# Order of GpSimd's residual sums, and an earlier start for one stream's expert rows, in a vision-language block with eight experts

## The chip, the cores and the metric

The kernel runs on one core of a Trainium2 chip. The metric is device time in microseconds of one execution, as the median of several. The core's engines work side by side, each through its own queue in order: TensorE (PE: matmuls; PEld: its weight loads), VectorE (DVE), ScalarE (ACT), GpSimd (POOL) and SyncE (SP), which issues most of the DMAs. They wait for each other by counting semaphores.

## The reference

Eight sequences of 192 tokens (64 image patches, 128 text tokens) of width 192, 1536 tokens in all, in float32:

```python
h = patches(x) @ W + b ; h = concat([h, txt])
h = h + attn_layer(layernorm(h))     # windowed softmax attention + linear attention + MLP
h = h + ffn_layer(layernorm(h))      # full causal attention, then the experts:

logits = x @ w_g                     # N x 8, N = 1536
_, topk_idx = top_k(logits, 2)       # first and second choice of each token
exp_mask = one_hot(topk_idx).transpose(1, 0, 2)               # all first choices, then all second
exp_rank = cumsum(exp_mask.reshape(2 * N, E), axis=0) - 1     # place in the expert's list
kept     = exp_mask * (exp_rank < cap)                        # cap = 480 rows for each expert
out[e]   = gelu(rows[e] @ fc_w[e] + fc_b[e]) @ pj_w[e] + pj_b[e]
y        = sum over kept choices of router_prob * out
```

What matters here: an expert's list takes every first choice before any second choice, in the order of the tokens. So a first choice's place depends only on the tokens ahead of it; a second choice's place depends on the count of all first choices.

## The kernel before

**Tiling.** The eight sequences are four pairs; a pair is three tiles of 128 tokens. Two streams, X and Y, each work through two pairs (turns u = 0 and u = 1): pair 0 is X's first, 1 is Y's first, 2 X's second, 3 Y's second. Each stream has a PSUM tensor of four banks (`ps_x`, `ps_y`) and its own SBUF buffers. The 63 steps of a turn (`turn_steps`) are woven by hand: the string `WOVEN` says which stream's next step follows, and `all_turns` walks it for each engine. So every engine has one fixed order, and an instruction that waits holds up all behind it on that engine.

**A norm.** DVE takes mean and variance (`ln`, L1005 and L1009), POOL makes the reciprocal root (`rstd`, L1348 and L1350), DVE writes the normalised tile with three `tensor_scalar`, one a tile (`lnx`, L1024, into `xhat`), PE turns it tile by tile (`turn` L510, `turn_packed` L516), and ACT scales it.

**POOL's residual sums.** In step `lnm` of the first layer, POOL follows `rstd("am")` with two sums over 128x576 into `h` (L1361, L1363; `a_lnm`). In step `ln2` of the second it follows `rstd("f2")` with the sum `hx_all = x2 + h` (L1371), then waits for `xhat` and copies it to `xh_all` (L1374; `f_ln2`). So the sums run while DVE is to write the three tiles of `xhat`. `xh_all` holds the rows that are scattered to the experts; its last column is the row's home, an identifier for token and choice.

**Routing.** The weave ends: x fproj, x ln2, y V, x ln2x, y fproj, y ln2, x x2T, y ln2x, x logit, y x2T, y logit. Pairs 0 and 1 are chosen, counted and ranked during turn 1 (`choose(0)`, `ranks(0)`, `find_slots(0)`), and their rows scattered there (`early_rows`). After the weave DVE runs `choose(1)` for pairs 2 and 3 at once (12 small instructions, L1153 to L1162), PE `ranks(1)` (12 small matmuls), and DVE `find_slots(1)` (14 small instructions, L1180 to L1206), which ends in the row numbers `sidx`. POOL then issues 12 indirect DMAs of 128 rows (L1379): three tiles of each of two pairs, all second choices, then all first choices. Between the two, DVE subtracts 1 from the home column (`first_ids`, L1211) once the second choices of the pair have been read.

**Experts.** SP waits for all scatters (semaphores `scattered0` to `scattered2`), reads the rows back (`rows_in`), and PE begins with `turn_rows(0, 0)`. Eight experts follow; then the rows come home, DVE weighs and adds them (L1303), and SP writes out.

Of the kernel before, what the change touches and what calls it, by code (L numbers as in the profile page):

```python
# [88 lines left out]
def build(nc, d, out):  # L89
    ctx = ExitStack()  # L90
    with ctx:
# [405 lines left out]
        def _(pe):  # L497
# [67 lines left out]

            def xT(c, u, g):
                if c.phase == 0:
                    if u == 0:
                        pe.wait_ge(ready, FILLS)
                        wait_loads("const")  # L570
                    if u == 1 and not first_to(c, ("f", "logit", 0)):
                        wait_loads("route")
                        ranks(0, c.ps)
# [205 lines left out]

            ranks(1, X.ps)  # L780

# [50 lines left out]

            pe.wait_ge(SEM["ranked"], 2)
            turn_rows(0, 0)
# [157 lines left out]
        def _(dve):  # L992
# [101 lines left out]
            def a_sST(c, u, g):  # L1094
                if u == 0 and g == 0:
                    dve.wait_ge(SEM["ld_keep"], LOADED["keep"])
                if u == 1 and g == 0 and not first_to(c, ("f", "logit", 0)):
                    first_ids(0, slice(0, STREAMS))
                need(dve, f"{c.n}_s_ST", u, g + 1)
# [42 lines left out]
            ids = xh_all[:, :, :, D]  # L1142
            desc_b = desc[:].unsqueeze(1).to_broadcast([P, AT_ONCE, EXPERTS])

            def per_expert(ap):
                return ap.unsqueeze(2).to_broadcast([P, AT_ONCE, EXPERTS])

            def choose(u):

                n = slice(AT_ONCE * u, AT_ONCE * (u + 1))  # L1150
                src = lg[:, n, :]
# [12 lines left out]

            def find_slots(u, ps):

                pairs = slice(STREAMS * u, STREAMS * (u + 1))
                flat = "p a t k e -> p (a t k) e"  # L1170
                wide = 2 * EXPERTS
                base = R.base[:].rearrange("p a k e -> p a (k e)")
                dve.wait_ge(SEM["rank_ps"], u + 1)
                if u == 0:
                    link(dve.memset(base[:, 0, :], 0.0))
                    link(dve.tensor_copy(R.off[:, 0, :], ebase[:]))
                    link(dve.tensor_scalar(R.off[:, 1, :], ebase[:], CAP - 1.0, None, ALU.add))
                for a in range(STREAMS):
                    p = STREAMS * u + a
                    link(dve.tensor_tensor(base[:, p + 1, :], base[:, p, :],  # L1180
                                           ps[:, 3, (TILES * STREAMS + a) * wide:(TILES * STREAMS + a + 1) * wide], ALU.add))
                if u == 1:
                    firsts = R.base[:, PAIRS, 0, :]
                    link(dve.tensor_tensor(R.base[:, pairs, 1, :], R.base[:, pairs, 1, :],
                                           firsts.unsqueeze(1).to_broadcast([P, STREAMS, EXPERTS]), ALU.add))
                    link(dve.tensor_tensor(R.off[:, 1, :], R.off[:, 1, :], firsts, ALU.add))
                dve.tensor_tensor(R.rank[:, pairs].rearrange("p a t k e -> p t a (k e)"),
                                  ps[:, 3, 0:TILES * STREAMS * wide].rearrange("p (t a n) -> p t a n", t=TILES, a=STREAMS),
                                  base[:, pairs, :].unsqueeze(1).to_broadcast([P, TILES, STREAMS, wide]), ALU.add)\
                   .then_inc(SEM["ranked"], 1)  # L1190
                dve.wait_ge(SEM["ranked"], u + 1)
                rank, kept, slotv = (b[:, pairs].rearrange(flat) for b in (R.rank, R.kept, R.slotv))
                slot, ks, dumpv, dumps, sidx = (b[:, pairs].rearrange("p a t k -> p (a t k)") for b in (R.slot, R.ks, R.dumpv, dump_id, R.sidx))
                link(dve.scalar_tensor_tensor(out=kept, in0=rank, scalar=float(CAP),
                                              in1=R.first[:, AT_ONCE * u:AT_ONCE * (u + 1), :, :].rearrange("p n k e -> p (n k) e"),
                                              op0=ALU.is_lt, op1=ALU.mult))
# [20 lines left out]
            def f_logit(c, u, g):
                need(dve, f"{c.n}_lg_ps", u)
                dve.tensor_copy(logits[:, pair(c, u), :, :], c.ps[:, 2, 0:TILES * EXPERTS]
                                .rearrange("p (t e) -> p t e", t=TILES)).then_inc(SEM[f"{c.n}_lg"], 1)  # L1220
                if u == 0 and not first_to(c, ("f", "logit", 0)):
                    dve.wait_ge(SEM["ld_route"], LOADED["route"])
                    dve.tensor_scalar(ids, home_id[:], 1.0, None, ALU.add).then_inc(SEM["ids"], 1)
                    for w in (X, Y):
                        need(dve, f"{w.n}_lg", 0)
                    choose(0)

# [41 lines left out]
            for j in range(1, 3):  # L1269
                first_ids(j, slice(STREAMS + j - 1, STREAMS + j))  # L1270

            def expert(u, j):
# [37 lines left out]
        def _(pool):  # L1310
# [42 lines left out]
            def a_lnm(c, u, g):  # L1353
# [185 lines left out]
```

## Time and profile before

| | us |
|---|---|
| median of 3 runs (668.84 to 676.16) | 674.32 |
| the profiled execution | 675.05 |
| its span, first to last instruction | 673.3 |
| TensorE's mean granted clock in it | 0.879 of full |
| PE busy | 557.0 |
| DVE busy | 300.5 |
| ACT busy | 179.8 |
| POOL busy | 132.6 |

Times in the rows below are from the start of the span. A row of the timeline gives the start, the busy time of a run of like instructions, their shapes and number, and in brackets how long the engine was idle before and what ended that. Rows of one run of instructions can overlap a little, since an engine's pipeline begins one before the last has ended. 1.65 us of the execution lie outside the span.

### The profile page before, as it was taken

The page shows a single profiled execution, that of the slowest core. Times are in us where ns is not written, and L with a number is a line of the kernel's source. Part 1 is how long each engine was busy: PE and PEld are TensorE (multiplying, and loading weights), DVE is VectorE, ACT ScalarE, POOL GpSimd, SP SyncE. Part 2 cuts the span into 40 slices and gives each one's busy share as a digit, 9 for nine tenths or more (in the row PEclk, how much of TensorE's full clock was granted, in tenths as well). Part 3 has the DMA queues.
Part 4 walks back from the last instruction along what each step waited for, and adds up shares of the span by engine and source line. Part 5 has one row for each costly group of instructions (what it writes and reads, how often), then busy time and mean ns, then how long its engine had stood idle before and what let it go on. Part 6 is the DMA issues. An engine that isn't in the chain of part 4 may idle for free.

```text
span 673.3 us, 11596 instructions
## 1 busy us (share of the span) xinstructions
PE 557.0 (83%) x4952; PEld 367.5 (55%) x4952; DVE 300.5 (45%) x770; ACT 179.8 (27%) x283; POOL 132.6 (20%) x203
## 2 busy tenths in 40 slices
PE   6897988699997869989888799887603999999980
PEld 5554555566654656545456467544601666666650
DVE  1466576743666456465485453656330111111104
ACT  1423431123333213134220224233100322222220
POOL 5100011421100133100024231001251222222230
PEclk9799996799999669699677799999655999999995
DMA  8690000000000000000000002400012244444206
GB/s 234 165 341 3 2 1 2 1 0 1 1 2 2 13 12 19 19 2 1 2 7 25 7 0 54 100 3 1 1 47 68 72 121 112 120 118 119 80 23 216
DMA packets 39314, 35.66 MB, mean 53 GB/s; under 512 B 12790, under 2 KB 33501, under 8 KB 39263
## 3 DMA queue, kind: packets, MB, share of 16 engines
q1 hardware_dynamic: 36574, 29.59, 15.7%
q0 software_dynamic: 2688, 5.33, 2.6%
q8 instruction: 39, 0.64, 0.4%
q14 instruction: 13, 0.10, 0.0%
HBM read 23.08 MB, written 11.82 MB: 52 GB/s over the span
## 4 chain that ended last, share of the span: by engine, by line
PE 70%; DVE 16%; ACT 5%; DMA 3%; issue 3%; POOL 2%; DVEq 0%; POOLq 0%; SPq 0%; ACTq 0%
PE ps_y L499 36%; PE ps_x L499 31%; DVE negm_y L1046 2%; DVE negm_x L1046 2%; PE ps_x L516 1%; DVE xhat_x L1024 1%; DVE work_y L1100 1%; DVE g_work_x L1303 1%; DVE xhat_y L1024 1%; DMA xb_rows<-xh_all,r_sidx 1%; DVE work_x L1100 1%; PE ps_y L510 1%; POOL xb_rows L1379 1%; PE ps_x L510 1%; DVE st_y L1005 1%
## 5 line engine op out<-in xcount | busy, mean ns | idle before, releaser
L1286 DVE TENSOR_TENSOR work_y<-ps_y,b_pj 120x192 f32<-120x192 f32 x32 | 11.4, 358 | 125.0 <-PE ps_y L499 125.0
L499 PE MATMUL ps_y<-work_y 16*64 16x64 f32 (+5 forms) x960 | 38.8, 322 | 4.2 <-ACT OT_y L906 3.0
L499 PE MATMUL ps_x<-work_x 16*64 16x64 f32 (+5 forms) x960 | 38.8, 321 | 2.3 <-ACT OT_x L906 1.5
L975 ACT ACTIVATE work_x<-ps_x,b_fc 128x480 f32<-128x480 f32 x32 | 19.4, 658 | 75.6 <-PE ps_x L499 75.6
L499 PEld LDWEIGHTS ps_y<-work_y 16*64 16x64 f32 (+3 forms) x960 | 25.4, 164 | 22.0 <-issue 14.6
L499 PEld LDWEIGHTS ps_x<-work_x 16*64 16x64 f32 (+3 forms) x960 | 25.5, 164 | 19.5 <-issue 16.1
L1402 POOL TENSOR_TENSOR OT_x<-OT_x,rec_x 128x384 f32<-128x384 f32 x6 | 6.0, 995 | 151.2 <-DVE rec_x L1071 151.2
L1434 POOL DMA_INDIRECT home_rows<-work_y,home x32 | 32.0, 1001 | 8.5 <-issue 8.5
L499 PE MATMUL ps_y<-w_tok,work_x 128*120 128x192 f32 x192 | 32.0, 326 | 0.0
L499 PE MATMUL ps_y<-w_m,work_x 128*120 128x192 f32 x192 | 31.9, 326 | 0.0
L499 PEld LDWEIGHTS ps_y<-w_tok,work_x 128*120 128x120 f32 x192 | 31.0, 183 | 0.7 <-issue 0.7
L499 PEld LDWEIGHTS ps_y<-w_m,work_x 128*120 128x120 f32 x192 | 31.1, 183 | 0.0
L1379 POOL DMA_INDIRECT xb_rows<-xh_all,r_sidx x24 | 23.6, 985 | 32.2 <-DVE r_sidx L1206 19.1
L516 PE MATMUL ps_x<-identf,work_y 120*128 120x120 f32 x64 | 9.1, 290 | 24.6 <-DMA work_y<-xb_rows 24.6
L1432 POOL TENSOR_TENSOR pool_carrier<-eps 128x1 f32<-128x1 f32 x32 | 5.9, 186 | 101.0 <-DVE work_y L1286 100.3
L499 PE MATMUL ps_x<-g_work_y,w_fc 128*128 128x480 f32 (+1 forms) x64 | 24.2, 622 | 1.3 <-ACT g_work_y L933 1.3
L516 PEld LDWEIGHTS ps_x<-identf,work_y 120*128 120x128 f32 x64 | 7.2, 152 | 29.6 <-issue 29.6
L1348 POOL TENSOR_TENSOR ve_x<-mv_x,eps 128x3 f32<-128x3 f32 x10 | 1.9, 191 | 108.2 <-DVE mv_x L1009 108.2
L499 PE MATMUL ps_x<-g_work_y,w_m 128*128 128x480 f32 (+1 forms) x64 | 22.6, 597 | 0.0
L499 PE MATMUL ps_y<-work_y,V_y 64*32 64x192 f32 (+1 forms) x384 | 17.4, 376 | 5.2 <-DVE work_y L1100 3.5
L898 ACT ACTIVATE work_x<-ps_x 128x1792 f32<-128x1792 f32 x8 | 13.3, 1665 | 30.8 <-PE ps_x L499 30.8
L1066 DVE STREAM_TRANSPOSE rec_x<-OT_x 128x384 f32<-128x384 f32 x18 | 10.3, 574 | 25.0 <-ACT OT_x L844 14.3
(291 smaller groups left out, 1121.7 us busy)
## 6 DMA issues: line engine op xcount, KB each, us to landing
xb_rows<-hx_all SPq DMA_DIRECT2D x10, 289.5 KB, 5.9
work_y<-xb_rows SPq DMA_DIRECT2D x8, 361.9 KB, 5.7
home_rows<-hx_all SPq DMA_DIRECT2D x8, 288.0 KB, 5.9
w_m<-e_pj_dram SPq DMA_DIRECT2D x4, 576.0 KB, 4.5
w_tok<-e_pj_dram SPq DMA_DIRECT2D x4, 576.0 KB, 3.9
w_fc<-e_fc_dram SPq DMA_DIRECT2D x8, 144.0 KB, 2.3
w_m<-e_fc_dram SPq DMA_DIRECT2D x8, 144.0 KB, 2.3
work_x<-home_rows SPq DMA_DIRECT2D x2, 576.0 KB, 4.9
```

Of the source, the lines that this page charges most:

```text
L499: return pe.matmul(out_, lhsT, rhs, start=start, stop=stop, skip_group_check=skip)
L510: last = pe.transpose(tile_cols(c.ps[0:HALF, s, 0:COLS], t), c.xhat[:, t, s * HALF:(s + 1) * HALF], identf[:])
L516: return [pe.transpose(ps[:, s, at], rows[:, s * P // 2:s * P // 2 + P], identf[0:n, 0:n]) for s in range(2)]
L898: act.activation(c.PT[g % 2][:], c.ps[:, :, 0:W_FULL], ACT.Exp).then_inc(SEM[f"{c.n}_P"], 1)
L975: act.activation(heT[:, m, :], ps[:, 0:CAP], ACT.Gelu, bias=b_fc[j][:, m:m + 1]).then_inc(SEM[n + "he"], 1)
L1024: dve.tensor_scalar(c.norms[name].dst(t), c.norms[name].src(t), c.mv[:, t, 0:1], rs[:, t:t + 1], ALU.subtract, ALU.mult).then_inc(SEM[f"{c ...
L1046: dve.tensor_reduce(c.negm[:, 1:3, :, HD + g].rearrange("p t h -> p h t"), c.ps[:, :, IMG:W_Q].rearrange("p h (t k) -> p h t k", t=2), AX, ...
L1066: dve.transpose(c.rec[:], o).then_inc(SEM[f"{n}_div"], 1)
L1100: dve.tensor_tensor(c.PT[g % 2][:], c.ps[:, :, 0:W_FULL], keep01[:].unsqueeze(1).to_broadcast([P, GH, W_FULL]), ALU.mult)\
L1286: dve.tensor_tensor(ob[j][:, t, :], Y.ps[0:SLOTS, 2 + t % 2, 0:D], b_pj[j][0:SLOTS, :], ALU.add)\
L1379: pool.indirect_dma_start(out=xb_dram, out_offset=bass.IndirectOffsetOnAxis(ap=R.sidx[:, p, t, k:k + 1], axis=0), in_=xh_all[:, p, t, :], ...
L1434: pool.indirect_dma_start(out=home_dram, out_offset=bass.IndirectOffsetOnAxis(ap=home[j][:, t:t + 1], axis=0), in_=ob[j][:, t, :], in_offs ...
```

## The change

1. **POOL's order.** In `a_lnm`, POOL waits for the three tiles of `xhat` before its two sums. In `f_ln2` it copies `xhat` to `xh_all` first and does the sum `hx_all` after it.
2. **Pair 2 alone, ahead of pair 3.** `choose` takes a slice of pairs. In turn 1, DVE runs `choose` for pair 2 directly after copying X's logits. PE runs `ranks` for pair 2 (into bank 3 of `ps_x`) ahead of Y's last logit matmuls. DVE then finds the rows of pair 2's **first** choices alone (`find_first_choices`, 10 small instructions), ahead of its copy of Y's logits.
3. **The rest.** After the weave: `choose` for pair 3, `ranks` for pair 3 (into `ps_y`), and `find_rest` (14 small instructions to the last row numbers): both choices of pair 3, and the second choices of pair 2.
4. **POOL's scatters.** Pair 2's first choices as soon as their numbers are there; pair 3's first choices; then the second choices of both. The home column of pairs 2 and 3 starts at the first choice's value and has 1 added between (`other_ids`), which DVE now does before it works out the weights.

```diff
-            def ranks(u, ps):
-                pe.wait_ge(SEM["fbcast"], u + 1)
-                chosen = R.fb[:, STREAMS * u:STREAMS * (u + 1), :, :, :].rearrange("p a t k e -> p t a (k e)")
-                wide = STREAMS * 2 * EXPERTS
+            def ranks(i, pairs, ps):
+                pe.wait_ge(SEM["fbcast"], i + 1)
+                chosen = R.fb[:, pairs, :, :, :].rearrange("p a t k e -> p t a (k e)")
+                wide = (pairs.stop - pairs.start) * 2 * EXPERTS
...
             def f_logit(c, u, g):                       # PE
+                if u == 1 and c.index == 1:
+                    ranks(1, slice(STREAMS, STREAMS + 1), X.ps)
                 need(pe, f"{c.n}_scaled", nth(SCALED_X, "f2", u))
...
-            ranks(1, X.ps)
+            ranks(2, slice(PAIRS - 1, PAIRS), Y.ps)
...
+            def find_first_choices(ps):
+                p = STREAMS
+                dve.wait_ge(SEM["rank_ps"], 2)
+                link(dve.tensor_tensor(base[:, p + 1, :], base[:, p, :], totals(ps, 0, 1), ALU.add))
+                ranked(1, slice(p, p + 1), ps)
+                rank, kept, slotv = (b[:, p, :, 0, :] for b in (R.rank, R.kept, R.slotv))
...
+                dve.tensor_copy(sidx, dumpv).then_inc(SEM["slots"], 1)
+
+            def find_rest(ps):
+                p, pairs = PAIRS - 1, slice(STREAMS, PAIRS)
+                dve.wait_ge(SEM["rank_ps"], 3)
+                link(dve.tensor_tensor(base[:, p + 1, :], base[:, p, :], totals(ps, 0, 1), ALU.add))
+                ranked(2, slice(p, PAIRS), ps)
...
+                places(pairs)
+                dve.tensor_copy(R.sidx[:, p], R.dumpv[:, p]).then_inc(SEM["slots"], 1)
+                dve.tensor_copy(R.sidx[:, STREAMS, :, 1], R.dumpv[:, STREAMS, :, 1]).then_inc(SEM["slots"], 1)
...
             def f_logit(c, u, g):                       # DVE
+                if u == 1 and c.index == 1:
+                    find_first_choices(X.ps)
                 need(dve, f"{c.n}_lg_ps", u)
                 dve.tensor_copy(logits[:, pair(c, u), :, :], c.ps[:, 2, 0:TILES * EXPERTS]
                                 .rearrange("p (t e) -> p t e", t=TILES)).then_inc(SEM[f"{c.n}_lg"], 1)
...
+                if u == 1 and c.index == 0:
+                    need(dve, "x_lg", 1)
+                    choose(slice(STREAMS, STREAMS + 1))
...
-            choose(1)
+            choose(slice(PAIRS - 1, PAIRS))
             dve.tensor_tensor(R.dm[:], R.m[:, 1, :], R.m[:, 0, :], ALU.subtract).then_inc(SEM["dm"], 1)
-            find_slots(1, X.ps)
+            find_rest(Y.ps)
+            for j in range(1, 3):
+                other_ids(j, slice(STREAMS + j - 1, STREAMS + j), 1.0)
...
             def a_lnm(c, u, g):                         # POOL
...
                 need(pool, f"{c.n}_x2", 2 * u)
+                need(pool, f"{c.n}_ln_out", norm_use("am", u))
                 pool.tensor_tensor(c.h[:], c.x2[:], c.h[:], ALU.add).then_inc(SEM[f"{c.n}_hx2"], 1)
...
             def f_ln2(c, u, g):
                 rstd("f2")(c, u, g)
+                need(pool, f"{c.n}_ln_out", norm_use("f2", u))
+                apart(pool)
+                pool.tensor_copy(xh_all[:, pair(c, u), :, 0:D], c.xhat[:]).then_inc(SEM[f"{c.n}_xh"], 1)
                 need(pool, f"{c.n}_x2", 2 * u + 1)
                 pool.wait_ge(SEM["zfill"], ZFILL)
                 apart(pool)
                 pool.tensor_tensor(hx_all[:, pair(c, u), :, :], c.x2[:], c.h[:], ALU.add).then_inc(SEM[f"{c.n}_hx"], 1)
-                need(pool, f"{c.n}_ln_out", norm_use("f2", u))
-                apart(pool)
-                pool.tensor_copy(xh_all[:, pair(c, u), :, 0:D], c.xhat[:]).then_inc(SEM[f"{c.n}_xh"], 1)
...
-            pool.wait_ge(SEM["slots"], 2)
-            for k in (1, 0):
-                for n in range(AT_ONCE, NT):
-                    j = n // TILES - 1
-                    if k == 0:
-                        pool.wait_ge(scat[j], 16 * TILES)
-                        pool.wait_ge(SEM["ids"], 2 + j)
-                    scatter(n, k, j)
+            def pair_rows(p, k):
+                for n in range(TILES * p, TILES * (p + 1)):
+                    scatter(n, k, p - 1)
+
+            need(pool, "x_xh", 1)
+            pool.wait_ge(SEM["slots"], 2)
+            pair_rows(2, 0)
+            need(pool, "y_xh", 1)
+            pool.wait_ge(SEM["slots"], 4)
+            pair_rows(3, 0)
+            pool.wait_ge(SEM["ids"], 3)
+            pair_rows(2, 1)
+            pool.wait_ge(SEM["ids"], 4)
+            pair_rows(3, 1)
```

## Rows read from the trace of the kernel before

**Rows 1.** The page: the chain that ended last, its shares by engine
```profile
PE 70%; DVE 16%; ACT 5%; DMA 3%; issue 3%; POOL 2%; DVEq 0%; POOLq 0%; SPq 0%; ACTq 0%
```

**Rows 2.** DVE's groups by form: busy us and mean ns of one, then idle before
```profile
L1024 DVE TENSOR_SCALAR xhat_y<-x_y,mv_y,rs_y 128x192 f32<-128x192 f32 x12 | 10.5, 926 | 4.2 <-POOL rs_y L1350 4.2
L1024 DVE TENSOR_SCALAR xhat_x<-x_x,mv_x,rs_x 128x192 f32<-128x192 f32 x12 | 7.6, 686 | 2.5 <-POOL rs_x L1350 2.5
```

**Rows 3.** Timeline of POOL and DVE around step lnm (two places)
```profile
373.97 1.40 POOL L1363 TENSOR_TENSOR h_x<-h_x,b_m 128x576 f32<-128x576 f32 x1
...
372.55 3.22 DVE L1024 TENSOR_SCALAR xhat_x<-x_x,mv_x,rs_x 128x192 f32<-128x192 f32 x3 [1.27 <-POOL rs_x L1350]
...
130.50 2.50 DVE L1024 TENSOR_SCALAR xhat_x<-x_x,mv_x,rs_x 128x192 f32<-128x192 f32 x3 [1.24 <-POOL rs_x L1350]
```

**Rows 4.** Timeline of POOL and DVE around step ln2 (three places)
```profile
468.59 1.40 POOL L1371 TENSOR_TENSOR hx_all<-x_x,h_x 128x576 f32<-128x576 f32 x1
...
468.94 1.46 DVE L1074 TENSOR_TENSOR OT_y<-OT_y,rec_y 128x384 f32<-128x384 f32 x1
470.33 0.95 DVE L1024 TENSOR_SCALAR xhat_x<-x_x,mv_x,rs_x 128x192 f32<-128x192 f32 x3
...
460.61 0.56 DVE L1074 TENSOR_TENSOR OT_x<-OT_x,rec_x 128x384 f32<-128x384 f32 x1
...
479.22 2.02 DVE L1024 TENSOR_SCALAR xhat_y<-x_y,mv_y,rs_y 128x192 f32<-128x192 f32 x3 [1.27 <-POOL rs_y L1350]
...
481.31 0.67 POOL L1374 COPY xh_all<-xhat_y 128x576 f32<-128x576 f32 x1 [0.76 <-DVE xhat_y L1024]
```

**Rows 5.** Timeline of PE at steps mT and x2T: idle before each
```profile
133.05 0.44 PE L516 MATMUL ps_x<-identf,xhat_x 128*128 128x128 f32 x2 [1.04 <-DVE xhat_x L1024]
...
150.59 0.41 PE L516 MATMUL ps_y<-identf,xhat_y 128*128 128x128 f32 x2 [0.60 <-DVE xhat_y L1024]
151.98 0.73 PE L516 MATMUL ps_y<-identf,xhat_y 128*128 128x128 f32 x4 [0.98 <-DVE xhat_y L1024]
```

**Rows 6.** Timeline of DVE and POOL, linear attention: an instruction beside one of POOL's
```profile
337.31 0.56 DVE L1084 TENSOR_SCALAR g_work_y<-ps_y 128x384 f32<-128x384 f32 x1
...
337.36 1.00 POOL L1402 TENSOR_TENSOR OT_x<-OT_x,rec_x 128x384 f32<-128x384 f32 x1 [9.45 <-DVE rec_x L1071]
...
337.90 0.87 DVE L1087 SCALAR_TENSOR_TENSOR work_y<-g_work_y 128x384 f32<-128x384 f32 x1
...
339.87 0.56 DVE L1087 SCALAR_TENSOR_TENSOR work_y<-g_work_y 128x384 f32<-128x384 f32 x1
```

**Rows 7.** Timeline from Y's logits to the first expert: PE, DVE, POOL
```profile
483.15 2.73 PE L499 MATMUL ps_y<-w_g,xnT_y 96*128 96x8 f32 x12 [0.76 <-ACT xnT_y L853]
...
486.20 0.20 DVE L1153 TENSOR_REDUCE r_m<-logits 128x6 f32<-128x48 f32 x1
...
489.12 0.42 PE L499 MATMUL ps_x<-r_fb,order 128*128 128x32 bf16 x9 [3.24 <-DVE r_fb L1162]
...
489.66 0.38 DVE L1180 TENSOR_TENSOR r_base<-r_base,ps_x 128x16 f32<-128x16 f32 x2 [0.52 <-PE ps_x L499]
...
492.82 0.17 DVE L1206 CAST r_sidx<-r_dumpv 128x12 int32<-128x12 f32 x1
...
493.79 1.06 POOL L1379 DMA_INDIRECT xb_rows<-xh_all,r_sidx  x1 [11.82 <-DVE r_sidx L1206]
...
507.80 0.96 POOL L1379 DMA_INDIRECT xb_rows<-xh_all,r_sidx  x1 [0.30 <-DMA xb_rows<-xh_all,r_sidx]
...
514.24 1.83 PE L516 MATMUL ps_x<-identf,work_y 120*128 120x120 f32 x8 [24.62 <-DMA work_y<-xb_rows]
```

**Rows 8.** Windows: us, busy PE, PEld, DVE, ACT, POOL; granted clock; DMA share, GB/s
```profile
135.00:138.00 3.00, 3.00 (x6) 1.31 (x8) 1.25 (x3) 1.01 (x1) 0.44 (x1) 0.51 0.00 0
...
375.00:378.00 3.00, 1.25 (x5) 0.90 (x6) 1.88 (x9) 1.79 (x3) 1.28 (x3) 0.81 0.00 0
378.00:381.00 3.00, 3.00 (x6) 1.18 (x6) 1.25 (x3) 0.73 (x1) 0.13 (x1) 0.50 0.02 5
```

More of the change, by code:

```diff
@@ L572, in xT @@
                         wait_loads("route")
-                        ranks(0, c.ps)
+                        ranks(0, slice(0, STREAMS), c.ps)
                     if u == 0 and first_to(c, ("a", "xT", 0)):
@@ L1142, in _, with choose, per_expert @@
             ids = xh_all[:, :, :, D]
[L1143 to L1150, printed above, removed]
+            def choose(pairs):
+                n = slice(TILES * pairs.start, TILES * pairs.stop)
+                tiles = n.stop - n.start
+                desc_b = desc[:].unsqueeze(1).to_broadcast([P, tiles, EXPERTS])
+                def per_expert(ap):
+                    return ap.unsqueeze(2).to_broadcast([P, tiles, EXPERTS])
                 src = lg[:, n, :]
@@ L1163, in choose @@
                    .then_inc(SEM["fbcast"], 1)
-            def find_slots(u, ps):
-                pairs = slice(STREAMS * u, STREAMS * (u + 1))
-                flat = "p a t k e -> p (a t k) e"
[L1171 to L1191, printed above, removed]
@@ new lines, in _, with totals, ranked @@
+            WIDE = 2 * EXPERTS
+            base = R.base[:].rearrange("p a k e -> p a (k e)")
+            def totals(ps, a, of):
+                at = (TILES * of + a) * WIDE
+                return ps[:, 3, at:at + WIDE]
+            def ranked(i, pairs, ps):
+                of = pairs.stop - pairs.start
+                dve.tensor_tensor(R.rank[:, pairs].rearrange("p a t k e -> p t a (k e)"),
+                                  ps[:, 3, 0:TILES * of * WIDE].rearrange("p (t a n) -> p t a n", t=TILES, a=of),
+                                  base[:, pairs, :].unsqueeze(1).to_broadcast([P, TILES, of, WIDE]), ALU.add)\
+                   .then_inc(SEM["ranked"], 1)
+                dve.wait_ge(SEM["ranked"], i + 1)
@@ new lines, in find_first_turn @@
+            def find_first_turn(ps):
+                dve.wait_ge(SEM["rank_ps"], 1)
+                link(dve.memset(base[:, 0, :], 0.0))
+                link(dve.tensor_copy(R.off[:, 0, :], ebase[:]))
+                link(dve.tensor_scalar(R.off[:, 1, :], ebase[:], CAP - 1.0, None, ALU.add))
+                for p in range(STREAMS):
+                    link(dve.tensor_tensor(base[:, p + 1, :], base[:, p, :], totals(ps, p, STREAMS), ALU.add))
+                pairs = slice(0, STREAMS)
+                ranked(0, pairs, ps)
+                places(pairs)
+                dve.tensor_copy(R.sidx[:, pairs], R.dumpv[:, pairs]).then_inc(SEM["slots"], 1)
@@ new lines, in find_first_choices @@
+            def find_first_choices(ps):
[4 more added lines that the diff above has]
+                rank, kept, slotv = (b[:, p, :, 0, :] for b in (R.rank, R.kept, R.slotv))
+                slot, ks, dumpv, dumps, sidx = (b[:, p, :, 0] for b in (R.slot, R.ks, R.dumpv, dump_id, R.sidx))
+                link(dve.scalar_tensor_tensor(out=kept, in0=rank, scalar=float(CAP), in1=R.first[:, TILES * p:TILES * (p + 1), 0, :],
+                                              op0=ALU.is_lt, op1=ALU.mult))
+                link(dve.tensor_tensor(slotv, rank, R.off[:, 0, :].unsqueeze(1).to_broadcast([P, TILES, EXPERTS]), ALU.add))
+                link(dve.tensor_tensor(slotv, slotv, kept, ALU.mult))
+                link(dve.tensor_reduce(slot, slotv, AX, ALU.add))
+                link(dve.tensor_reduce(ks, kept, AX, ALU.add))
+                link(dve.scalar_tensor_tensor(out=dumpv, in0=ks, scalar=0.0, in1=dumps, op0=ALU.is_equal, op1=ALU.mult))
+                link(dve.tensor_tensor(dumpv, dumpv, slot, ALU.add))
+                dve.tensor_copy(sidx, dumpv).then_inc(SEM["slots"], 1)
@@ new lines, in find_rest @@
+            def find_rest(ps):
[3 more added lines that the diff above has]
+                ranked(2, slice(p, PAIRS), ps)
+                firsts = R.base[:, PAIRS, 0, :]
+                second = R.rank[:, pairs, :, 1, :].rearrange("p a t e -> p (a t) e")
+                link(dve.tensor_tensor(second, second, firsts.unsqueeze(1).to_broadcast([P, AT_ONCE, EXPERTS]), ALU.add))
+                link(dve.tensor_tensor(R.off[:, 1, :], R.off[:, 1, :], firsts, ALU.add))
+                places(pairs)
+                dve.tensor_copy(R.sidx[:, p], R.dumpv[:, p]).then_inc(SEM["slots"], 1)
+                dve.tensor_copy(R.sidx[:, STREAMS, :, 1], R.dumpv[:, STREAMS, :, 1]).then_inc(SEM["slots"], 1)
@@ L1192, in find_slots, with places @@
+            def places(pairs):
+                flat = "p a t k e -> p (a t k) e"
+                n = slice(TILES * pairs.start, TILES * pairs.stop)
                 rank, kept, slotv = (b[:, pairs].rearrange(flat) for b in (R.rank, R.kept, R.slotv))
-                slot, ks, dumpv, dumps, sidx = (b[:, pairs].rearrange("p a t k -> p (a t k)") for b in (R.slot, R.ks, R.dumpv, dump_id, R.sidx))
+                slot, ks, dumpv, dumps = (b[:, pairs].rearrange("p a t k -> p (a t k)") for b in (R.slot, R.ks, R.dumpv, dump_id))
@@ L1222, in f_logit @@
                     dve.wait_ge(SEM["ld_route"], LOADED["route"])
-                    dve.tensor_scalar(ids, home_id[:], 1.0, None, ALU.add).then_inc(SEM["ids"], 1)
+                    link(dve.tensor_copy(ids[:, STREAMS:PAIRS], home_id[:, STREAMS:PAIRS]))
+                    dve.tensor_scalar(ids[:, 0:STREAMS], home_id[:, 0:STREAMS], 1.0, None, ALU.add).then_inc(SEM["ids"], 1)
                     for w in (X, Y):
                         need(dve, f"{w.n}_lg", 0)
-                    choose(0)
+                    choose(slice(0, STREAMS))
+                if u == 1 and c.index == 0:
+                    need(dve, "x_lg", 1)
+                    choose(slice(STREAMS, STREAMS + 1))
             dve.wait_ge(ready, FILLS)
@@ L1268, in _ @@
                                        R.p[:, k, :].rearrange("p (a t) -> p a t", t=TILES), ALU.mult))
-            for j in range(1, 3):
-                first_ids(j, slice(STREAMS + j - 1, STREAMS + j))
             def expert(u, j):
```

17 lines of the change are left out of this document (6 added, 11 removed).

## The prediction

> **What bounds the kernel now.** I read the page first. The chain that ended last is 70% PE and 16% DVE [rows 1], so most of the time goes with matmuls that nothing here touches. The change can only take out places where PE waits. For those I read DVE's groups by form, then the timeline around each norm.
>
> The groups show one thing that does not fit. A norm writes three tiles of 128x192. Three free ones take 0.95 us together, so about 0.37 each with the pipeline's overlap [rows 4]. From `x2` they average 0.69 (X) and 0.93 us (Y) over 12 each [rows 2]. The timeline says why: POOL's sum starts with them. At 372.55 the three tiles take 3.22 us, while POOL's first sum runs from 372.5 and its second, of 1.40, from 373.97 [rows 3]. At 479.22 they take 2.02, beside one sum of the 1.40 kind that the row at 468.59 shows [rows 4]. At 468.94 Y's `tensor_tensor` takes 1.46, where X's same one took 0.56 alone [rows 4]. PE waits right behind [rows 5].
>
> Not every DVE instruction is held. Beside a POOL multiplication from 337.36 to 338.36, a `tensor_scalar` that reads PSUM runs its 0.56 through; the next instruction, with both inputs in SBUF, takes 0.87, and 0.56 when POOL is idle [rows 6]. I need that below.
>
> The last part is the tail: from 483.15 (Y's logits) to 514.24 (first expert) almost every step hangs on the one before [rows 7]. It is choosing (486.20 to 489.06), ranking on PE, 14 DVE instructions (489.66 to 492.99), 12 scatters from 493.79, the last starting at 507.80, then landing and reading back.
>
> **Part 1: the sums wait.** What it adds: one wait on POOL in `a_lnm`, and the sums come about 1 us later. Queued behind them on POOL is the other stream's `rstd`. It matters at the two places of `lnm` in X, where Y's norm follows closely; the sums then end about as late as before or earlier (3.22 of blocked tiles becomes 0.95, then 2.9 of sums), so I price it at nothing. If the cover were gone, Y would be late by at most the 0.95.
>
> There are eight places, four in `lnm`, four in `ln2`. What each gives:
>
> - X `lnm`, turn 0: the three tiles take 2.50 [rows 3]; weight copies of POOL stand ahead of the sums and stay. The last tile's wait on PE, 1.04 [rows 5], goes: 1.0.
> - Y `lnm`, turn 0: PE waits 0.60 and 0.98 [rows 5], and it has other matmuls until the first of these: 1.6. Turn 1 has the same pattern, again 1.6.
> - X `lnm`, turn 1: 3.22 less 0.95 is 2.3 [rows 3]. PE had nothing else: 2.3.
> - X `ln2`, both turns: DVE's `tensor_tensor` of Y loses its 0.9 (1.46 less 0.56) [rows 4]. It leads to Y's fproj: twice 0.9. I count the first here and the second in the tail.
> - Y `ln2`, both turns: 2.02 less 0.95 is 1.1 [rows 4]. Again the second is in the tail.
>
> Outside the tail that is 1.0 + 1.6 + 1.6 + 2.3 + 0.9 + 1.1 = 8.5 us. Below, these could be worth half, if PE, freed early, only meets its next wait sooner. Above they are bounded by the waits themselves. I take all: the order is fixed, and the other stream's next step also lies behind the same PE queue, so it moves too.
>
> **Part 2: the tail.** I work in the old trace's times. Y's tiles start at 479.22 and end at 480.17 instead of 481.24. DVE copies X's logits (0.2) and begins `choose` for pair 2 at 480.4. Twelve instructions took 486.20 to 489.06 for twice the width [rows 7], 0.24 each. At half width I take 0.22, 2.65 in all, between 0.20 and 0.24. But now POOL's copy (0.67) and sum (1.40) [rows 4] follow the tiles, from 480.2 to 482.3, and most of `choose` has both inputs in SBUF, the kind that was held [rows 6]. So one instruction waits until 482.3, and `choose` ends near 484.5, not 483.05. This is where the stall goes that Part 1 removed: 1.4 us of it lands here.
>
> The Trainium skill, "SBUF — State Buffer", section "Who interferes with whom", says the same of the cause: the shared port pair is an exclusive lock, and a DVE instruction with two SBUF inputs contends with a GpSimd one that reads SBUF. The rows above agree. It adds that `tensor_reduce` never contends; no row here shows that, and it would change nothing but which instruction is held.
>
> Behind `choose` PE ranks pair 2: 0.05 to start and 0.52 until DVE goes on (489.12 to 489.66, [rows 7]), so 485.1. Y's logit matmuls, 2.73, are queued behind it on PE and had been ready at about 482.1. They now end at 487.8; before, 485.88. The change thus delays the second stream here, in spite of its earlier tiles. DVE finds pair 2's first choices meanwhile: 10 instructions of 0.22, 485.1 to 487.3, hidden by the 2.73. The first three scatters start at 488.1, the same 0.8 after the indices as 493.79 is after 492.99 [rows 7], and last 3.8, ended by 491.9.
>
> Then logits copy to 488.1, `choose` for pair 3 2.65 to 490.75, ranks 0.57 to 491.3, and 14 instructions in `find_rest`, as many as ran from 489.66 to 492.99: 3.35, to 494.65. Less the 0.9 of Y's `tensor_tensor` at 468.94: 493.75. Before it was 492.99. So the last indices come 0.75 late. Behind them stand 9 scatters and not 12. Twelve start from 493.79 to 507.80, 1.27 apart; three fewer save 3.8. The second choices wait for the home columns: pair 2's rows are read long before, and pair 3's third scatter lands about 2.5 us after its start, when three more scatters still run. Hidden; if not, up to 2 us. SP's wait for all scatters and the 3.9 of reading back stay.
>
> Tail: 3.8 less 0.75 is 3.0, the 0.9 and 1.1 of Part 1 being inside. If the small instructions are not held it is 4.5; if the delays add up as 14 or 12 full 0.24, 2.5.
>
> **A cost that only a page prices.** Scatters now run beside DVE's small instructions of pair 3. The Trainium skill, same page, warns that DVE copies in its two-port mode keep GpSimd from writing the descriptors of such DMAs. No row here shows it, and these three scatters have 2 us of slack ahead of the others, so the sum would be the same.
>
> **Sum.** 675.05 (profiled execution; 0.7 above the median) less 8.5 less 3.0 is 663.5.
>
> **TensorE's clock.** After the waits at 372 to 378, where PE is busy 1.25 of 3 us, the granted clock falls: 0.81, then 0.50 for 378 to 381 with PE busy throughout; at 135 to 138 it is 0.51 [rows 8]. These are the levels 2.4 and 1.2 GHz. Work at half clock costs half its time: about 1.5 in each of these two windows, 1.5 more around the second. The waits ahead of them shrink by 1.0 and 2.3. Whether the clock then stays up no row tells: between nothing and 4.5 I take 2.5. This gives 661.0, and on the median's footing 0.7 less, so I say **661 us**, 2% faster.
>
> **Rivals.**
>
> - *The clock takes its part back, or gives none* (0.20). Each shift of the work moves where the clock falls. The three runs lie 7.3 us apart. Time: 663.5 to 667.
> - *The clock gives everything* (0.12): 4.5 and more at other places: 655 to 658. By the Trainium skill, "TensorE: Matmul & The Clock Gate", Part 1, the clock is reduced by idleness and restored by sustained work, which speaks for this.
> - *Two streams absorb it* (0.13). Half of the 8.5 is met again as a later wait of PE on the other stream: 663.5 plus 4.2, 668. For it: two streams exist to hide such waits. Against: PE was idle in each of these places, so they were not hidden.
> - *The tail does nothing* (within the others' spans, 0.05): the second stream's delay reaches 3.8, if `choose` is held three times. Time: 664. POOL has only two instructions there, so little speaks for it.
> - *Slower* (0.02). The place is the expert stage, which is matmuls without pause. Were TensorE's clock at half for long there, each 2 us of it cost 1. To be above 681 it takes 17.5 us more than my sum without clock, so 35 us more at the low level. The trace has 0.879 on average; nothing speaks for it.
>
> **Numbers.** The likeliest (0.48) is 658 to 664, at 661. The range 655 to 669 takes in the clock's bounds and half of Part 1. About 1%, 6.7 us, is what a measurement of this kernel can tell from no change: faster below 667.6. Faster 0.84, within 1% 0.13, slower 0.03.
>
> **What would show it.** Three tiles of `xhat` from `x2` at 0.95 in all eight places, averages near 0.37; Y's `tensor_tensor` back at 0.56; PE's waits at `lnm` down to 0.2. In the tail, a small two-input instruction of `choose` held for about 1.2 us; Y's logits later relative to its tiles; three scatters alone, then nine in a row. Wrong if the tiles stay long (then POOL's `rstd` or something else held them), or if the first expert starts less than 8 us earlier than 514.24.

## The result, and the profile after

| | before | after |
|---|---|---|
| median, us | 671.58 (6 runs, 668.44 to 676.16) | 650.19 (6 runs, 646.43 to 650.79) |
| ratio | | 0.964, 95% interval 0.9596 to 0.9684 |
| span of the profiled execution | 673.3 | 648.8 |
| TensorE's mean granted clock in it | 0.879 | 0.899 |

The kernel is 21.4 us faster, where 13 were forecast, and outside the range of 655 to 669. Ratios leave out runs more than 1.5% above the fastest of their kernel; in the session of e5 to e8 one run of the kernel before (658.73) leaves only three of its thirteen, so the medians there are over all runs.

What the forecast said of POOL's sums shows line by line. First the norms, from DVE's groups by form of the kernel after:

```profile
L1026 DVE TENSOR_SCALAR xhat_x<-x_x,mv_x,rs_x 128x192 f32<-128x192 f32 x12 | 4.2, 403 | 2.5 <-POOL rs_x L1396 2.5
L1026 DVE TENSOR_SCALAR xhat_y<-x_y,mv_y,rs_y 128x192 f32<-128x192 f32 x12 | 3.8, 374 | 4.2 <-POOL rs_y L1396 4.2
```

926 and 686 ns [rows 2] have become 374 and 403. Seven of the eight places take 0.95 to 0.96 us; X's `lnm` of turn 0 takes 1.30, beside the weight copies of POOL that stay, and was 2.50:

```profile
131.74 1.30 DVE L1026 TENSOR_SCALAR xhat_x<-x_x,mv_x,rs_x 128x192 f32<-128x192 f32 x3 [1.23 <-POOL rs_x L1396]
```

PE's timeline at the same steps, kernel after:

```profile
132.43 1.11 PE L516 MATMUL ps_x<-identf,xhat_x 128*128 128x128 f32 x6 [0.40 <-DVE xhat_x L1026]
...
148.37 0.82 PE L516 MATMUL ps_y<-identf,xhat_y 128*128 128x128 f32 x6
...
372.49 0.82 PE L516 MATMUL ps_y<-identf,xhat_y 128*128 128x128 f32 x6
```

The waits of 1.04, 0.60 and 0.98 [rows 5] are down to 0.40 at one place and gone at the others. Then the timeline of the tail in the kernel after, from Y's last norm to the first expert (POOL, DVE and PE):

```profile
455.37 0.19 POOL L1394 TENSOR_TENSOR ve_y<-mv_y,eps 128x3 f32<-128x3 f32 x1 [3.71 <-DVE mv_y L1011]
...
456.55 0.96 DVE L1026 TENSOR_SCALAR xhat_y<-x_y,mv_y,rs_y 128x192 f32<-128x192 f32 x3 [1.26 <-POOL rs_y L1396]
...
457.85 0.42 DVE L1157 TENSOR_TENSOR r_eq<-logits,r_m 128x24 f32<-128x24 f32 x1
458.31 1.32 DVE L1158 TENSOR_TENSOR r_cand<-r_eq,desc 128x24 f32<-128x24 f32 x1
...
458.20 1.39 POOL L1421 TENSOR_TENSOR hx_all<-x_y,h_y 128x576 f32<-128x576 f32 x1
...
461.64 0.41 PE L499 MATMUL ps_x<-r_fb,order 128*128 128x16 bf16 x9 [2.99 <-DVE r_fb L1165]
...
461.99 2.71 PE L499 MATMUL ps_y<-w_g,xnT_y 96*128 96x8 f32 x12
...
465.04 1.06 POOL L1426 DMA_INDIRECT xb_rows<-xh_all,r_sidx  x1 [5.45 <-DVE r_sidx L1214]
...
472.10 0.96 POOL L1426 DMA_INDIRECT xb_rows<-xh_all,r_sidx  x1 [3.47 <-DVE r_sidx L1228]
...
482.24 0.96 POOL L1426 DMA_INDIRECT xb_rows<-xh_all,r_sidx  x1 [0.30 <-issue]
...
488.72 1.83 PE L516 MATMUL ps_x<-identf,work_y 120*128 120x120 f32 x8 [20.60 <-DMA work_y<-xb_rows]
```

The tiles take 0.96. The sum now meets `choose`, and one instruction of 24 elements a partition, `r_cand`, takes 1.32 instead of 0.18. Y's logit matmuls stand behind `ranks`. Three scatters go ahead, nine follow.

**Where the 24.4 us of the two spans lie.** I cut both traces at the same instructions: POOL's first of a norm (`ve`) and the first scatter. Lengths in us; the last two columns split the change into PE's waits and PE's busy time:

| stretch, from | before | after | change | in PE's waits | in PE's busy time |
|---|---|---|---|---|---|
| start to X's `lnm`, turn 0 | 129.34 | 130.59 | +1.3 | +0.4 | +0.8 |
| to X's norm of the second layer | 28.44 | 23.67 | -4.8 | -2.8 | -2.0 |
| to X's `ln2` | 61.48 | 61.49 | 0.0 | 0.0 | 0.0 |
| to the first scatter | 45.23 | 43.83 | -1.4 | -1.0 | -0.4 |
| to X's `so`, turn 1 (**stretch D**) | 93.95 | 81.17 | -12.8 | +0.1 | -12.9 |
| to X's norm of the second layer, turn 1 | 43.49 | 37.63 | -5.9 | -3.4 | -2.5 |
| to X's `ln2`, turn 1 | 65.57 | 68.32 | +2.8 | -0.2 | +3.0 |
| the tail, to the first expert | 46.74 | 42.02 | -4.7 | -4.0 | -0.7 |
| experts and end | 159.01 | 160.11 | +1.1 | -0.4 | +1.5 |
| all | | | -24.4 | -11.3 | -13.2 |

More than half is stretch D, where the change edits nothing. The windows of it, first before, then after (columns as in [rows 8]):

```profile
264.49:358.44 93.95, 83.93 (x1020) 49.41 (x1020) 54.72 (x105) 24.95 (x39) 12.97 (x13) 0.82 0.03 11
```

```profile
259.58:340.75 81.17, 71.03 (x1020) 41.39 (x1020) 54.66 (x105) 24.88 (x39) 12.98 (x14) 0.98 0.04 12
```

The same 1020 matmuls, and DVE, ACT and POOL busy to within 0.1 us. Only PE's busy time has fallen, by 12.9, with the granted clock up from 0.82 to 0.98. At the stretch's start, windows of 4 us, before and after:

```profile
264.00:268.00 4.00, 2.84 (x40) 1.70 (x40) 2.30 (x5) 0.84 (x2) 2.90 (x3) 0.96 0.15 49
268.00:272.00 4.00, 4.00 (x9) 2.43 (x9) 2.46 (x5) 0.77 (x2) 3.09 (x4) 0.50 0.22 74
```

```profile
259.00:263.00 4.00, 2.83 (x41) 1.70 (x40) 2.30 (x6) 0.93 (x2) 2.81 (x3) 1.00 0.14 49
263.00:267.00 4.00, 3.92 (x44) 2.32 (x43) 2.60 (x5) 0.98 (x2) 3.08 (x4) 1.00 0.22 74
```

PE does the same work with the same waits (2.84 and 2.83 busy of 4). In one trace the clock falls to 1.2 GHz behind it, in the other it stays at 2.4. So the questions were: does each half of the change do what its steps said, and does the clock in stretch D follow from the shorter waits, or only from where they fall?

### The profile page after: what moved, and what is told of

It is laid out like the page before. It is cut to its first block, busy times and chain, and to the rows that moved or that the text cites. A ratio compares the mean times of both kernels' runs of the same rounds, so it can differ in the third digit from the quotient of the medians.

```text
span 648.8 us, 11639 instructions
## 1 busy us (share of the span) xinstructions
PE 543.8 (84%) x4964; PEld 360.2 (56%) x4964; DVE 294.7 (45%) x793; ACT 179.4 (28%) x283; POOL 132.5 (20%) x203
## 4 chain that ended last, share of the span: by engine, by line
PE 71%; DVE 15%; ACT 5%; issue 3%; POOL 3%; DMA 3%; DVEq 0%; SPq 0%; POOLq 0%; ACTq 0%
PE ps_y L499 36%; PE ps_x L499 32%; DVE negm_x L1048 2%; DVE negm_y L1048 2%; PE ps_x L516 1%; DVE work_y L1102 1%; POOL xb_rows L1426 1%; DVE g_work_x L1349 1%; DVE work_x L1102 1%; ACT work_y L900 1%; PE ps_y L510 1%; DMA w_tok<-w_tok_dram 1%; DVE xhat_x L1026 1%; DMA work_x<-home_rows 1%; DMA work_y<-xb_rows 1%
## 5 line engine op out<-in xcount | busy, mean ns | idle before, releaser
L1068 DVE STREAM_TRANSPOSE rec_x<-OT_x 128x384 f32<-128x384 f32 x18 | 10.3, 574 | 24.4 <-ACT OT_x L846 14.3
```

What stands on the lines that cost most here:

```text
L1068: dve.transpose(c.rec[:], o).then_inc(SEM[f"{n}_div"], 1)
```

## The experiments

**e1, POOL's order alone.** The kernel before with both reorderings of POOL and the tail as it was.

> Kernel before with only POOL's order changed (both in lnm and in ln2); the tail as before. Theory A (the stalls alone): the eight places give 8.5 outside the tail and 2.0 in it, so 10.5 us less than before, about 661; TensorE's clock as before, 0.88. Theory B (the stalls, and the clock's low stretches with them): the work between 264 and 358 us of the old trace runs at the full clock as it did in the changed kernel, 10 to 13 us more, so 648 to 652. Rival C (the clock came from the tail's change or from chance): 661 or anything, without the stretch at full clock.

Measured: 650.87 us (ratio 0.9705, 0.9653 to 0.9756), D at 81.19, clock 0.899. Theory B's number. So the sums' order brings nearly the whole gain, stretch D included.

**e2, the tail alone.** The kernel after with POOL's two steps as before:

```diff
-                need(pool, f"{c.n}_ln_out", norm_use("am", u))
...
-                need(pool, f"{c.n}_ln_out", norm_use("f2", u))
-                apart(pool)
-                pool.tensor_copy(xh_all[:, pair(c, u), :, 0:D], c.xhat[:]).then_inc(SEM[f"{c.n}_xh"], 1)
                 need(pool, f"{c.n}_x2", 2 * u + 1)
...
                 pool.tensor_tensor(hx_all[:, pair(c, u), :, :], c.x2[:], c.h[:], ALU.add).then_inc(SEM[f"{c.n}_hx"], 1)
+                need(pool, f"{c.n}_ln_out", norm_use("f2", u))
+                apart(pool)
+                pool.tensor_copy(xh_all[:, pair(c, u), :, 0:D], c.xhat[:]).then_inc(SEM[f"{c.n}_xh"], 1)
```

> Kernel after with POOL's order as before: sums first. The tail's new order alone. From the prediction's steps: Y's tiles take 2.02 again, choose for pair 2 meets only the copy of 0.67 and ends at the same time; the last indices come 1.65 later than before and three scatters fewer stand behind them (3.8): 2.1 us less than before, 669.5. All before 478 us should be as in the kernel before, the clock too. Rival: the tail gives nothing or loses, 671.6 or more. Rival B's mirror: if the clock between 264 and 358 rises here too, 10 us less, it has nothing to do with the sums.

Measured: 670.61 against 672.38, ratio 0.9964 (0.9919 to 1.0008). The total cannot be told from no change. The profiled execution says more: up to X's last `ln2` every stretch from 126 us on is the kernel before's to 0.03 us (D is 93.97), and the tail is 43.62 where it was 46.74, 3.1 less and not 2.1.

**e3 and e4, the two steps apart.** The kernel before with only the wait in `lnm`, and only the reorder in `ln2`.

> Kernel before with only the wait of the sums in step lnm. Theory A: 1.0 + 1.6 + 2.3 + 1.6 = 6.5 us less, 665. The first two (2.6) lie ahead of the stretch 264 to 358. Theory B: if moving the work by 2.6 is enough for that stretch's clock, 10 more, 655; if not, 665.

> Kernel before with only the copy ahead of the sum in step ln2. Theory A: 0.9 + 1.1 + 2.0 = 4.0 us less, 667.6. Theory B: 2.0 of it lie ahead of the stretch 264 to 358; if that decides the clock there, 10 more, 657.

Measured: e3 657.0 (ratio 0.9794, 0.9732 to 0.9856), e4 653.43 (0.9745, 0.9685 to 0.9805). Alone they bring 15.4 and 19.0, together 21.5 (e1). They do not add, in good part because both hold the same piece: D is 85.03 in e3, 81.14 in e4 and 81.19 in e1, and can be shortened only once. Both are far below theory A (665 and 667.6), and near or below theory B (655 and 657). The window of D in e4, with two of the eight stalls gone ahead of it:

```profile
259.05:340.19 81.14, 71.06 (x1020) 41.39 (x1020) 54.63 (x105) 24.89 (x39) 12.99 (x13) 0.98 0.04 12
```

**e5 and e6, the same kernels later by a little.** Into both kernels, three DVE instructions in turn 0's full attention, where the clock is full in each:

```diff
                 need(dve, f"{c.n}_R_ps", use(c, u))
+                if c.phase == 1 and u == 0 and c.index == 0:
+                    for i in range(3):
+                        dve.transpose(spare[i][:], keep01[:, 0:COLS])
```

> Kernel before with three extra DVE transposes of 0.6 us, into spare buffers, in the first full-attention step of X's turn 0 (step R, near 190 us), where the clock is full: 1.8 us of added work and nothing taken out. Theory B, sharpened (what the clock gives back hangs on where the later waits fall, not on how long they are): the low stretches between 220 and 370 change although no wait there does, and the time moves by several us either way, perhaps below the kernel before. Rival D (the clock follows from the length of the waits alone): the low stretches stay, and the time is 0 to 1.8 us above before, 672 to 674.

Measured: the ten runs lie between 663.46 and 675.35, median 667.02, against 673.90 over the thirteen runs of the kernel before in that session. The recorded ratio, 1.0035 (0.9937 to 1.0133), sets seven of the ten beside three of the thirteen, and shows no change. The mean clocks say more: 0.896 or 0.897 in five of the ten runs, which the kernel before reached in one of its 43 runs in these sessions; 0.892 in two; 0.880 or 0.881 in three, which run as long as the kernel before. The profiled one, at 0.897, has a span of 664.9, 8.4 less than the profiled one of the kernel before, with work added and nothing taken out. Its own stretch grew by 0.6, and D is:

```profile
264.77:349.54 84.77, 75.19 (x1020) 44.55 (x1020) 54.61 (x105) 24.94 (x39) 12.99 (x14) 0.92 0.04 12
```

9.2 less than before, the same 1020 matmuls. So no stall need go for the clock to stay up there. One trace against one does not say how often the added work does it.

> Kernel after with the same three transposes. Theory B, sharpened: the low stretches between 220 and 360 change, 5 to 13 us lost, 656 to 664. Rival D: shorter waits keep the clock up wherever they fall, 650 to 652.

Measured: 648.73 (646.51 to 649.2), D at 80.80. My theory missed: the kernel after keeps its clock in D when moved by 0.6. The rival's number, 650 to 652, is the nearer one here, and the rival fails in e5.

**e7, the last sum out of the way.** Y's sum of turn 1 is moved behind the last scatter:

```diff
-                need(pool, f"{c.n}_x2", 2 * u + 1)
-                pool.wait_ge(SEM["zfill"], ZFILL)
-                apart(pool)
-                pool.tensor_tensor(hx_all[:, pair(c, u), :, :], c.x2[:], c.h[:], ALU.add).then_inc(SEM[f"{c.n}_hx"], 1)
+                if u == 0 or c.index == 0:
+                    residual(c, u)
...
             pair_rows(3, 1)
+            residual(Y, 1)
```

> Kernel after with Y's last residual sum moved behind the last scatter on POOL, so that choose for pair 2 meets only the copy. If the held instruction is worth the 1.4 us that the prediction gave it: the first r_cand of pair 2 takes 0.2 and not 1.33, the last indices come 1.3 earlier and the time is 1.3 us less, 648.9. Rival: the tiles' hold is hidden by Y's logits being late for another reason, no change, 650.2.

Measured: 645.69 (644.5 to 647.16), where 648.9 was forecast. The tail is 40.80 in the profiled execution, 1.2 less than in the kernel after's. The rest of the difference lies where the edit changes nothing, above all in the first stretch, 3.5 shorter. DVE's timeline in it:

```profile
454.11 0.43 DVE L1157 TENSOR_TENSOR r_eq<-logits,r_m 128x24 f32<-128x24 f32 x1
454.57 0.18 DVE L1158 TENSOR_TENSOR r_cand<-r_eq,desc 128x24 f32<-128x24 f32 x1
```

`r_cand` is back at 0.18; `r_eq` still meets the copy (0.43). The held instruction was on the path: its 1.14 is nearly all of the 1.2.

**e8, PE kept busy ahead of the experts.**

```diff
             pe.wait_ge(SEM["ranked"], 3)
+            pe.wait_ge(scat[1], 16 * AT_ONCE)
+            for _ in range(24):
+                mm(Y.ps[:, 0, 0:W_FULL], identb[:], mask_t["full"][:])
```

> Kernel after with 24 bf16 matmuls of 128x448 whose results nobody reads, on PE between pair 2's last scatter having landed and the first expert. If the low clock at the start of the experts (until 497.9 in the kernel after) comes from PE's idleness ahead of it, the first expert starts at the full clock: 3 to 3.6 us less, 647. If the fillers run past the arrival of the rows, they cost what they overrun, up to 2. Rival: the clock stays low in spite of them, no change or worse, 650 to 652.

Measured: 647.37 (643.04 to 648.76); the profiled execution is the fastest of the four. PE's timeline and, below it, a window (columns as in [rows 8]), first of the kernel after, then of e8:

```profile
491.84 5.47 PE L499 MATMUL ps_x<-g_work_y,w_fc 128*128 128x480 f32 x8 [1.28 <-ACT g_work_y L935]
```

```profile
490.00:495.00 5.00, 3.72 (x7) 1.35 (x5) 0.00 (x0) 1.39 (x2) 0.00 (x0) 0.50 0.00 0
```

```profile
477.07 7.37 PE L499 MATMUL ps_y<-mask_t_full,identb 128*128 128x448 bf16 x24 [12.77 <-DMA xb_rows<-xh_all,r_sidx]
484.62 1.04 PE L516 MATMUL ps_x<-identf,work_y 120*128 120x120 f32 x8 [0.18 <-DMA work_y<-xb_rows]
487.04 2.88 PE L499 MATMUL ps_x<-g_work_y,w_fc 128*128 128x480 f32 x8 [1.38 <-ACT g_work_y L938]
```

```profile
490.00:495.00 5.00, 5.00 (x16) 1.81 (x16) 0.00 (x0) 3.70 (x5) 0.00 (x0) 1.00 0.00 0
```

24 matmuls end 0.18 before the rows arrive, and the expert's first eight take 2.88, not 5.47. The stretch of experts and end is 156.6 instead of 160.1, and 156.6 again in e11. So the low clock at the experts' start comes from PE's idleness ahead of them. The gain is not sure: in e12 (below) the same 24 matmuls ended 1.22 before the rows arrived (1.03 in e11), the clock fell again at 495.6, the first eight took 4.53 and the stretch 158.2.

**e9 and e10, fillers in the middle.** The same filler, with 2 ahead of x2T in X, 8 in Y and 2 ahead of each logit, in the kernel before and after.

> Kernel before with matmuls whose results nobody reads (bf16, 128x448) in PE's waits at the x2T and logit steps of both turns: 2 and 8 ahead of x2T in X and Y, 2 ahead of each logit. If the low clock from 223 to 281 comes from PE's idleness and thin matmuls there, and the later low stretch at 322 only follows in its train, the clock rises there and the kernel before gets some 8 to 13 us of the changed kernel's gain with POOL's order untouched: 660 to 665. Rival: clock unchanged, the fillers cost their own time, 2 to 4 us more, 674 to 677.

Measured: 666.96 (664.83 to 667.46), ratio 0.9901 (0.9861 to 0.9941). The fillers bring 7 us to the kernel before; in the profiled execution D is 85.02, 8.9 less. The stretches they stand in gain 0.5 (44.72) and, in the tail, 2.1 (44.63). My number was 660 to 665: the direction holds, the size was too large.

> Kernel after with the same fillers. With the clock up in both kernels between 215 and 360, what is left of the difference is the stalls and the tail: e9 less 10 to 12 us, if the prediction's direct sum of 11.5 is right; e9 less 20 if the direct sum was too small. In itself: low stretches of 20 us between 221 and 249 go, 5 to 8 us less than after, 643 to 646.

Measured: 652.05 (645.81 to 654.97), a miss: 643 to 646 was forecast, and the kernel after has 650.19. The four runs have mean clocks of 0.894 to 0.911, in the order of their times, so this pair cannot weigh the stalls alone, as I had meant it to. The profiled one, with D at 80.98, is the fastest of the four; two are at 655.

**e11 and e12, put together.**

> Kernel after with both edits of e7 and e8: Y's last sum behind the scatters, and 24 filler matmuls ahead of the first expert. Additive from e7 (1.2 in the tail) and e8 (3.5 at the experts' start, in the profiled executions): 643 to 645.

Measured: 645.45 (644.76 to 646.2), ratio 0.96 (0.9531 to 0.9668) against 0.964 for the change itself. That is 3 us by the ratios and 5 by the medians, and the intervals overlap.

> e11 with the fillers of e10 as well. If the clock's stretches can be bought one by one: e11 less 5 to 8 us, 636 to 640. Rival: the fillers overrun PE's waits and eat it, 644.

Measured: 648.62 (645.55 to 652.98), a miss. Two of the four runs, 645.55 and 645.83, are as fast as e11's; two, 651.41 and 652.98, are not. The profiled execution is the slowest, 8.2 longer than e11's, with twenty-eight matmuls more over the two turns. The windows of the stretch ahead of D and of D, then D's start:

```profile
213.84:253.55 39.71, 36.12 (x256) 26.65 (x256) 23.79 (x92) 11.21 (x19) 10.84 (x18) 0.87 0.04 11
253.55:347.48 93.93, 83.90 (x1020) 49.40 (x1020) 54.74 (x105) 24.96 (x39) 12.97 (x14) 0.82 0.03 11
```

```profile
253.00:257.00 4.00, 2.83 (x41) 1.70 (x40) 2.30 (x5) 0.91 (x2) 2.84 (x3) 0.96 0.14 49
257.00:261.00 4.00, 4.00 (x9) 2.50 (x10) 2.46 (x5) 0.70 (x2) 3.08 (x4) 0.50 0.22 74
```

Here the stretch with the fillers is 4.0 shorter (39.71, and 43.70 in e11) and the next is 12.8 longer: D is 93.93, the kernel before's 93.95 again, with all eight stalls gone. Of the 28 runs of kernels with POOL's new order and without these fillers (after, e1, e6, e7, e8, e11) none is above 652.26; with them e10 has two at 655, and e12 two that are 5 us and more above all of e11's. That the fillers bring the long D back in some executions is likely from this, not shown: only one execution of each kernel has a trace.

## Why the prediction was wrong, step by step

- **What bounds the kernel.** Right. Seven of the eight places of `xhat` are at 0.95, the eighth at 1.30, and Y's `tensor_tensor` is at 0.56 again.
- **The waits, 8.5 and 3.0.** Near. PE's waits fell by 7.2 in the three stretches that hold the places and by 4.0 in the tail; over the whole kernel they fell by 11.3, from 116.3 to 105.0 (span less PE busy), where the sum without the clock was 11.5. The rival "two streams absorb it" would have left 4.2 of the 8.5, and is not borne out.
- **Part 1, 8.5 us outside the tail.** The stretches that hold the places (X's `lnm` to the second layer in both turns, and `ln2` in turn 0) lost 4.8, 5.9 and 1.4, 12 in sum, against 2.6, 3.9 and 2.0; the one at `ln2` gave 0.6 less than foretold. PE's waits account for 2.8, 3.4 and 1.0 of it, 7.2 in sum, and PE's busy time at equal counts of matmuls for the other 4.8. In the first stretch the granted clock is 0.94 before and 1.00 after, and the kernel before ran at 0.51 from 135 to 138 [rows 8]. The split is only as good as this: a clock at half speed also hides waits, and no run has a fixed clock.
- **"I price it at nothing": the other stream's `rstd` behind the sums.** Wrong by up to 0.8 at one place. In the kernel after, POOL's two sums run to 358.85 and Y's `ve` starts at once at 358.80, though its input was ready 1.3 earlier; DVE idles 2.50 and then PE 0.81:

```profile
357.45 1.40 POOL L1410 TENSOR_TENSOR h_x<-h_x,b_m 128x576 f32<-128x576 f32 x1
358.80 0.19 POOL L1394 TENSOR_TENSOR ve_y<-mv_y,eps 128x3 f32<-128x3 f32 x1
...
359.97 1.25 DVE L1026 TENSOR_SCALAR xhat_y<-ps_y,mv_y,rs_y 128x192 f32<-128x192 f32 x3 [2.50 <-POOL rs_y L1396]
...
361.27 0.86 PE L510 MATMUL ps_y<-identf,xhat_y 128*96 128x128 f32 x6 [0.81 <-DVE xhat_y L1026]
```

  The cover was X's matmuls ahead of it on PE. They take 2.40 for eight, and took 4.51 before, where the clock was at 0.50 [rows 8]. Part of this wait had been hidden by slow matmuls.
- **Part 2, the tail, 3.0.** Measured 4.7. From Y's last `ve` to the first expert, which leaves the 0.9 of Y's `tensor_tensor` out, it is 33.35 after (455.37 to 488.72) and was 36.20 before (478.04 to 514.24): 2.85 where the steps gave 2.1. The three scatters' 3.8 is right to 0.1: from the first scatter of the last group to the first expert it is 16.62, and was 20.45. The lateness of the last indices was sized at 1.65 and is 1.0 (16.73 after `ve_y`, 15.75 before); the instructions at half width are shorter and the ranks' handover took less. The rest of the 4.7 is the 0.9 of Y's `tensor_tensor`, as foretold (PE's wait for it is 2.73, and was 3.63), and the clock again: Y's fproj took 4.88, against 5.83.
- **The stall that moves to `choose`, 1.4.** Right: 1.32 for one instruction instead of 0.18, worth 1.2 by e7. The Trainium skill, "SBUF — State Buffer", section "Who interferes with whom", says that a DVE instruction with two SBUF inputs contends with a GpSimd one that reads SBUF. This trace agrees: `r_cand` has two and met the sum, `r_eq` has two and met the copy (0.42). The tiles of `xhat`, with one tile and two scalar columns as inputs, were held as well (1.45 to 1.56 a tile, 0.37 free), and that sentence does not cover them.
- **TensorE's clock, "between nothing and 4.5 I take 2.5".** This is the step that failed. The bound came from the low windows next to the waits that go, and took it that the clock elsewhere would stay as it was. PE's busy time fell by 13.2 (557.0 to 543.8), 12.9 of it in stretch D, which no edit touches. Over the fourteen traces D has three lengths, 81, 85 and 94, and in the kernel before, e3 and the kernel after its mean clocks are 0.82, 0.92 and 0.98. The length does not follow from how much waiting is taken out: e5 takes none out and has 85, e12 takes all of it out and has 94. The rival "the clock gives everything" had the right sign, a chance of 0.12 and an end at 655.
- **What D's length does go with.** The traces narrow it. These windows (columns as in [rows 8]) lie on both sides of the clock's last return to full speed ahead of D, first in the kernel before, then after:

```profile
251.99:253.99 2.00, 2.00 (x5) 1.43 (x5) 0.64 (x3) 0.33 (x1) 0.00 (x0) 0.50 0.00 0
253.99:255.99 2.00, 2.00 (x10) 1.44 (x9) 0.95 (x8) 0.98 (x2) 1.18 (x3) 1.00 0.00 0
```

```profile
246.70:248.70 2.00, 2.00 (x7) 1.85 (x6) 0.00 (x0) 0.25 (x1) 0.00 (x0) 0.50 0.00 0
248.70:250.70 2.00, 2.00 (x9) 1.42 (x8) 1.22 (x10) 0.83 (x3) 0.42 (x3) 1.00 0.00 0
```

  From this return to D's start it is 10.5 us before (253.99 to 264.49) and 10.9 after (248.70 to 259.58). Over all traces it is 10.1 to 10.3 in the three with D at 85 (e3, e5, e9), 10.5 in the three with 94 (before, e2, e12) and 10.85 to 11.3 in the eight with 81 (after, e1, e4, e6, e7, e8, e10, e11). So 0.4 us in where the same matmuls fall against the clock's last change goes with 12.8 us. The bands do not overlap, but they were read off afterwards, and no run was built to move a kernel from one into another.
- **The forecast's sum without the clock** was 11.5. The spans' 24.4 less D's 12.8 is 11.6, but that holds other gains and losses of the clock (+3.0 in the stretch before the last `ln2`). The 11.3 of PE's waits is the better measure of it.

**What stays open.** Why the distance from the clock's last return decides D's length, if it does, and which of the kernels would keep its clock there if the weave were changed. How often each kernel has a long or a short D is not known either. The times of the kernel before go with its mean clock from run to run, with nothing edited: 0.897 at 658.73, 0.889 or 0.890 at 665.4 to 669.1, 0.877 to 0.879 at 670.6 to 677.4. So a single profiled execution can show one of several patterns, and the 12.8 is the difference of two executions. That the new order gains some 21 us rests on the runs: of the kernel before 49 are on record, none below 658.73; the twelve of the kernel after and of e1 are all at 652.26 or less.

## What to carry to other kernels

Here a POOL sum or copy that reads SBUF stretched a DVE instruction beside it to its own end, where that one read SBUF too. Try such a sum where DVE reads PSUM or waits, and look where the stall lands next: here on the first long overlap in a chain of small two-input instructions, 1.3 us for 24 elements a partition. Where the granted clock of a kernel moves between 1.00 and 0.50 in stretches, as here, an edit gives its direct sum and moves these stretches over all of the kernel. Cut both traces at the same instructions and compare PE's waits and its busy time at equal counts of matmuls, each for itself, before a gain is put down to the edit. Bound the clock's term by all low stretches downstream of the first edit, not by those beside it, and run each kernel several times, since the stretches move from run to run as well.

## What was not expected of the hardware

- The same 40 matmuls with the same waits (2.84 and 2.83 us busy of 4) are followed by a granted clock of 0.50 or of 1.00. The stretch that begins with them took 81, 85 or 94 us in fourteen traces, and which of the three went with a few tenths of a microsecond in how long after the clock's last return to full speed it began.
- The clock's pattern can repeat from build to build where the work ahead is the same: in the profiled executions e2's stretches are the kernel before's to 0.03 us, although its start is 2.8 us shorter. Other executions of either kernel have other mean clocks (0.879 and 0.889, 0.880 and 0.891).
- 24 matmuls of 128x448 in bf16, of no use to the result, took 7.37 us of a wait and gave back 3.5 in the experts behind it (e8); in e12 they gave back 1.9. In e12's profiled execution fillers in the middle shortened their own stretch by 4.0, and the next was 12.8 longer.
